# Head attention: the scaling of the chosen heads, the turns of the input and the router in other steps

## The edit

```diff
-    H_STEPS = [(0, 0), (0, 1), (0, 2), (0, 2), (0, 3), (0, 4), (0, 4), (0, 5)]
-    MEAN_STEP = (1, 0)
-    LOGIT_STEP = (1, 2)
-    ROUTER_STEPS = [(1, 3), (1, 5), (1, 6), (1, 7)]
+    H_STEPS = [(0, 0), (0, 2), (0, 3), (0, 3), (0, 4), (0, 4), (0, 5), (1, 0)]
+    MEAN_STEP = (1, 2)
+    LOGIT_STEP = (1, 4)
+    ROUTER_STEPS = [(1, 5), (1, 6), (1, 7), (2, 3)]
...
-                            if prep and (s, c) == (2, 4):
+                            if prep and (s, c) == (3, 2):
                                 scale_heads(n + 1, 1 - u)
```

## What the kernel has to compute

```python
h = _ln_t(t)
logits = h.mean(axis=1) @ Wr + br
_, top_idx = jax.lax.top_k(logits, 6)
m = one_hot(top_idx).sum(axis=1) + logits - stop_gradient(logits)
q, k, v = ((h @ W + b) * m for W, b in ((Wq, bq), (Wk, bk), (Wv, bv)))   # heads apart
ctx = softmax(q @ k.T / sqrt(32)) @ v
x = ctx @ Wo + bo + h
t = t + (x - mean(x)) / sqrt(var(x) + EPS) * ln_g + ln_b
```

## Where the time went without the edit

| | |
|---|---|
| profiled execution | 3696.41 us |
| span of the trace | 3694.4 us |
| PE busy | 3335.8 us (90%) |
| DVE busy | 2714.7 us (73%) |
| ACT busy | 2257.3 us (61%) |
| POOL busy | 1456.9 us (39%) |
| 2805.0 to 2829.4 us: PE, DVE, ACT busy | 20.20, 16.11, 18.92 us |
| 2829.4 to 2853.8 us: PE, DVE, ACT busy | 22.17, 20.78, 19.52 us |

### Its profile

The page is one execution under the profiler, slowest core; times in us unless marked ns, Lnnn a source line. Parts: engine busy times, 40 slices in busy tenths (PEclk is TensorE's granted clock), DMA queues, the critical chain, the costliest instruction groups (busy, mean ns, idle before and its releaser), DMA issues. The chain is left out here.

```text
span 3694.4 us, 65555 instructions
## 1 busy us (share of the span) xinstructions
PE 3335.8 (90%) x18046; PEld 1927.0 (52%) x18046; DVE 2714.7 (73%) x5169; ACT 2257.3 (61%) x5369; POOL 1456.9 (39%) x1544
## 2 busy tenths in 40 slices
PE   7969999999999999947999999968888888888897
PEld 3434444444444444436888888844444444434443
DVE  4468888888888888756888888846677677766765
ACT  3434444444444444355777777746877778777785
POOL 2144444444444444272222222221254454544535
PEclk9979999999999999968999999978999999999997
DMA  9999989889999899541000000011222322232221
GB/s 362 370 356 345 333 333 351 324 328 338 349 340 342 336 343 347 221 171 37 17 17 17 17 17 17 17 64 45 84 74 64 91 72 65 78 87 64 59 66 55
DMA packets 230577, 647.44 MB, mean 175 GB/s; under 512 B 31142, under 2 KB 127942, under 8 KB 229958
## 3 DMA queue, kind: packets, MB, share of 16 engines
q0 software_dynamic: 82944, 453.02, 32.7%
q1 hardware_dynamic: 147398, 191.91, 16.4%
HBM read 520.21 MB, written 79.18 MB: 162 GB/s over the span
## 5 line engine op out<-in xcount | busy, mean ns | idle before, releaser
L697 PE MATMUL b_acc<-b_sampled,b_w 128*128 128x512 f32 x2592 | 1210.8, 594 | 0.0
L632 DVE SCALAR_TENSOR_TENSOR b_mix<-shared,b_weight,b_mix 128x384 f32<-128x384 f32 x864 | 531.8, 621 | 140.6 <-ACT b_mix L655 82.6
L697 PEld LDWEIGHTS b_acc<-b_sampled,b_w 128*128 128x128 f32 x2592 | 449.1, 191 | 347.5 <-issue 347.5
L664 ACT ACTIVATE b_sampled<-b_tps 128x384 f32<-128x384 f32 x576 | 282.7, 491 | 566.5 <-PE b_tps L715 556.6
L1988 DVE TENSOR_REDUCE e_neg_top<-e_next 128x1 f32<-128x1024 f32 x384 | 469.8, 1224 | 211.1 <-PE e_next L2301 171.4
L632 DVE SCALAR_TENSOR_TENSOR b_mix<-b_got,b_weight,b_mix 128x384 f32<-128x384 f32 x864 | 530.8, 619 | 92.6 <-ACT b_mix L655 55.9
L2140 ACT ACTIVATE e_unused<-e_next,e_neg_top 128x1024 bf16<-128x1024 f32 x384 | 430.1, 1120 | 117.1 <-DVE e_neg_top L1988 104.8
L2155 ACT ACTIVATE e_prob<-e_s 128x512 f32<-128x512 f32 x768 | 416.9, 598 | 125.3 <-PE e_s L2313 124.3
L588 POOL DMA_INDIRECT shared<-corner_table,b_index x288 | 294.7, 1023 | 418.7 <-DVE b_mix L632 291.9
L588 POOL DMA_INDIRECT b_got<-corner_table,b_index x288 | 292.6, 1016 | 356.8 <-DVE b_mix L632 282.7
L715 PEld LDWEIGHTS b_tps<-ident,b_mix 128*128 128x128 f32 x1728 | 223.0, 142 | 371.9 <-issue 328.2
(11 more groups left out here) (225 smaller groups left out, 5360.2 us busy)
## 6 DMA issues: line engine op xcount, KB each, us to landing
corner_table<-y SPq DMA_DIRECT2D x32, 1536.0 KB, 14.8
e_stack<-e_high SPq DMA_DIRECT2D x384, 64.0 KB, 2.0
shared<-in_x SPq DMA_DIRECT2D x8, 1536.0 KB, 10.1
c_x<-in_x SPq DMA_DIRECT2D x16, 768.0 KB, 4.4
tokens<-y SPq DMA_DIRECT2D x64, 192.0 KB, 1.9
e_tok<-tokens SPq DMA_DIRECT2D x8, 1536.0 KB, 7.3
e_stack<-e_low SPq DMA_DIRECT2D x192, 64.0 KB, 2.0
shared<-tokens SPq DMA_DIRECT2D x8, 1536.0 KB, 7.2
```

The lines of the kernel that those rows point to most:

```text
L632: ins = nc.vector.scalar_tensor_tensor(dst[:], src[:, q * C:(q + 1) * C], weight[g][:, q, k, i:i + 1], dst[:], ALU.mult, ALU.add)
L664: nc.scalar.activation(sampled[s % 2][:, :, i * P:(i + 1) * P], tps[t % 2][:, 0:C].rearrange("p (o q) -> p o q", q=P), ACT.Copy).then_inc( ...
L697: last = nc.tensor.matmul(acc[g][co][:], w_conv[:, k, ci, co * P:(co + 1) * P], sampled[s % 2][:, ci], start=(k == 0 and ci == 0), stop=(k ...
```

## Forecast, written ahead of the run

No single engine was taken as the bound in head attention: late VectorE operations on the shared bank idle TensorE and ScalarE. 14 + 7 - 10 = 11 us faster, 3693 to 3682 us, 8 times in 10 between 3665 and 3698 us.

## Timing with the edit

New time over old: 0.9979, so close to no change.

The changed kernel took 3685.9 us (median of 13 runs, 3680.18 to 3695.08), the kernel before 3693.16 us (13 runs). The ratio is 0.9979, with a 95% interval of 0.9969 to 0.9989: 7 to 8 us faster.

A forecast was written before the change was run, and what follows sets the result against it.

The forecast's parts named there:

- GpSimd's order and the wait for the residual: Step (3, 1): with the scaling behind residual 5, nearly all of VectorE's 15.1 us of waits goes, 12 to 15 us.
- One turn of the input leaves the step in which VectorE adds the accumulator's halves: Accumulator's step: TensorE waits 2.11 us for VectorE's copy; a turn moved out gains 1 us an image, 7 us.
- The router's last part: Step (2, 3): 1.2 us of VectorE just ahead of an output tile, of which about 0.7 us shows.
- The queue: Head 2: loads start 1 to 2 us later, head 3's row behind them; perhaps 0.7 us reaches TensorE at (3, 0).
- a way to a slower kernel: Late router holds loads and row back 3 us in each of 7 images, moved turns crowd; 3702 us, slower 0.15.

## Afterwards

### Why the prediction was right in sum and wrong in its terms

Steps are named (head, tile of that head); an image has 6 heads of 8 tiles.

The change made the kernel 7 to 8 us faster (ratio 0.9979), where 11 us were forecast. It is the difference of two larger amounts: moving the scaling gains 24 us, and moving the turns, the mean and the router to other steps takes about 16 us of it back. Moved alone, the scaling gave 3669.79 us against 3693.76 us; the moved steps alone, without it, gave 3715.81 us. The forecast had 14 us on the one side, and 10 us less 7 us on the other, so its errors went in opposite directions, and that the sum came near is luck.

*GpSimd's order and the wait for the residual: the mechanism was right, the size too small.* The forecast was that VectorE's wait for GpSimd's residual, 2.5 us in each of six images, would go when GpSimd scales the heads later, and 12 to 15 us with it. The wait went entirely, in the changed kernel and with the scaling alone. But 3.7 us of each image went with it (from 15.5 to 11.9 us between steps (3, 0) and (3, 5)). The forecast priced a wait by its own length. Before, TensorE stood idle for up to 2.88 us at this wait and its granted clock then averaged 0.75 to 0.86 over the stretch; without the wait it is 1.00. In whole microseconds of such a fall the granted clock is 0.50, 1.2 GHz, and outside of it 1.00. The Trainium skill, "TensorE: Matmul & The Clock Gate", Part 1, has these two states, 1.2 and 2.4 GHz, in its table, and the trace agrees.

*One turn of the input leaves the step in which VectorE adds the accumulator's halves: about right.* 1 us an image was forecast. TensorE's waits for the copied tiles fell from 17.6 to 7.8 us, but its waits ahead of the same transposes for the bank to be released rose from 3.8 to 8.2 us, so about half of that is a net gain. Heads 0 and 1 are together 0.9 us shorter than with the scaling alone (51.0 against 51.9 us); in three other kernels with the same moved turns they took 50.0 to 50.4 us.

*The router's last part: this is the step that failed.* It gives the heads whose weights are loaded, and moved from step (1, 7) to (2, 3). It was said to show with 0.7 us there, and the loads behind it with 0.7 us more, 10 us in all, with nothing for the clock and nothing for crowding elsewhere. The traces give 4.6 us in each of the six images against the kernel with the scaling alone, in three parts:
- 1.2 us between step (1, 5) and step (2, 0), which the sum didn't price. The logits and the router's first part now share VectorE with the row of step (1, 5) and with the other parts right behind it. The stretch is as long with the last part in (2, 0), so it belongs to the pieces that moved into head 1; which of them was not tried. In the third image three of the router's small operations ended there only with a GpSimd product (0.91 to 0.99 us, in place of 0.17 to 0.31 us), two before the change.
- 1.3 us between step (2, 0) and step (2, 5), the last part's own time ahead of an output tile. It lasts 1.8 us there, not 1.2 us, as its cast ended only with a GpSimd product. Moving the part to (2, 0) did not win this back.
- 2.1 us behind step (2, 5), at TensorE's low clock (mean 0.62 in four images, 0.81 in two). With the last part in (2, 0) the clock of this stretch stayed at 1.00, the stretch fell from 11.4 to 9.1 us and the kernel to 3678.39 us. The clock then fell ahead of step (2, 5) in five of six images (mean 0.75 to 0.88 from (2, 0) on), where it cost at most 1.0 us. Four added products on VectorE in (2, 3) whose result nothing uses, with only the scaling moved beside them, brought the fall behind step (2, 5) back in five of six images and took 3689.26 us; in (2, 0) they took 3678.01 us, and 1.33 us of VectorE's time in place of 2.89 us.

The last two terms are the main cause of the small gain, 3.4 of the 4.6 us: the change took one late piece with a fall of the clock behind it out of head 3 (GpSimd's residual) and put another ahead of it (the router's last part). The traced execution of the changed kernel is the longest of its 13, 9 us over their median, so its trace shows more of this loss than the median has. By the medians the moved steps cost about 16 us, and 7 us of them went when only the last part moved from (2, 3) to (2, 0).

*The queue: not the cause.* The forecast let the late loads hold back the row of head 3, which SyncE sends behind them. The changed kernel's waits show hardly more of it than before (TensorE waited 1.3 us in all for rows, 1.0 us before), and with the row issued ahead of the loads it got slower, 3711.66 us, as TensorE then waited 23.5 us in all for the next stacks, against 6.3 us. The forecast also named a way to a slower kernel: late loads and rows cost 3 us in each of 7 images and outweigh the saved wait. The size was near, as the moved steps alone lost 22 us, but the loads and the row were not what cost it.

What stays open: the timed runs spread over 15 us, from 3680.18 to 3695.08 us. A fall to 0.62 costs about 1.2 us more than one to 0.81 (11.8 against 10.6 us for the stretch), and six images add up, so executions may differ in how often the clock stays low for long. This is argued from one trace and not shown. Nor is it shown what makes the clock fall in one image and not in the next.

### What to carry to other kernels

Price a wait on the critical path by the stretch behind it, not by its length: look at the granted clock there, since here 2.5 us of waiting cost 3.7 us, and a piece of work that lengthened its own stretch by 1.3 us cost 3.4 us with the one behind it. Before moving small operations into another step, check what VectorE does ahead of the next operation that frees a shared bank, and what GpSimd runs at that moment. And try the parts of a combined change one by one: here one line alone was worth three times the whole.

### What the runs showed of the hardware

Small VectorE operations stretched until a GpSimd product (TENSOR_TENSOR) ended. The router's cast of 6 numbers took 0.17 us in (1, 7) and in (2, 0) and 0.94 us in (2, 3), from 2866.72 to 2867.66 us, while GpSimd's product ran from 2866.62 to 2867.64 us. The four added products took 308 ns each in (2, 0), where GpSimd was idle, and 640 ns in the mean in (2, 3), beside GpSimd's products. Two products of the router's last part (L1914, L1915) did not stretch beside a GpSimd TENSOR_SCALAR: they took 0.22 and 0.23 us in (2, 3) while it ran from 2864.82 to 2866.47 us, and 0.23 us each in (2, 0) with GpSimd idle. The Trainium skill, "SBUF — State Buffer", section "Who interferes with whom", says that the second of the two to issue blocks fully for the whole instruction, for a VectorE operation with two SBUF inputs against a GpSimd one that reads SBUF, and for casts and copies in a mode that uses both ports. The four added products and the end of the cast agree with that. The two products beside the TENSOR_SCALAR, which reads SBUF too, do not, and here the measurement decides.

In the changed kernel a mean granted clock of 0.62 or 0.81 over 9 us followed waits of TensorE of at most 1.6 us, 1.00 and 1.59 us in the third image, where it had been busy for 10.5 of the 13.9 us from (2, 0) to the row of head 3. At the same place of one kernel, that with the added products in (2, 3), it was 1.00, 0.81 and 0.62 in different images of one execution.
